# Second attention of a two-layer block: q, k, v projected as three products of rounded parts and remainders

### Which function is being tuned?

```python
x = x + _layernorm(_L0_attn_ref(_layernorm(x), w_qkv, w_out))
# second block, on _layernorm(x):  H = 16 heads, DH = 64
h = layernorm(x, ln_g, ln_b)
q = (h @ Wq).reshape(B, S, H, DH).transpose(0, 2, 1, 3)      # Wq, Wk, Wv: 128 x 1024
k = (h @ Wk).reshape(B, S, H, DH).transpose(0, 2, 1, 3)
v = (h @ Wv).reshape(B, S, H, DH).transpose(0, 2, 1, 3)
q = l2norm(q) * q_scale
k = l2norm(k) * k_scale
logits = jnp.where(causal, jnp.einsum('bhid,bhjd->bhij', q, k) * 10.0, NEG_INF)
out = jnp.einsum('bhij,bhjd->bhid', jax.nn.softmax(logits), v)
out = out.transpose(0, 2, 1, 3).reshape(B, S, H * DH) @ Wo
h = layernorm(out, ln_g, ln_b)
# gate softmax over 8 experts, gelu MLPs of width 512, weighted sum, layernorm
x = x + _layernorm(that)
```

### Which lines change?

Each of Wq, Wk and Wv is split once by GpSimd into an FP32R rounded part (`wqkv_hi`) and a remainder (`wqkv_lo`, in the place of the raw weights); `hT` is rounded to `hT_hi` by ScalarE and its remainder `hT_lo` is formed by GpSimd, once a batch. Each projection becomes three FP32R products, rounded by rounded, rounded by remainder and remainder by rounded, accumulated in PSUM. A v product now covers one half of the tokens for two pairs of heads (256 columns), where it covered all tokens of one pair in two groups of 128 columns. GpSimd's copy of the second layer norm's output moves one step later.

```diff
+        wqkv_hi = over("wqkv_hi", work_at, [P, 3, H2 * D2], F32R)
+        wqkv_lo = over("wqkv_lo", wqkvo_at, [P, 3, H2 * D2], F32R)
+        hT_hi, hT_lo = (over(f"hT_{n}", work_at + (3 * H2 * D2 + i * S) * 4, [P, S], F32R) for i, n in enumerate(("hi", "lo")))
...
+            def b_weight_parts():
+                pool.wait_ge(s_wb, 16 * 5)
+                pool.wait_ge(a_st, turn_of[NB - 3, "c", NP - 1] + 1)
+                for i in range(3):
+                    raw = wqkvo[:, i * H2 * D2:(i + 1) * H2 * D2]
+                    nc.gpsimd.tensor_tensor(wqkv_hi[:, i, :], raw, one[:, :].broadcast_to([P, H2 * D2]), ALU.mult).then_inc(b_w_hi, 1)
+                    pool.wait_ge(b_w_hi, i + 1)
+                    nc.gpsimd.tensor_tensor(wqkv_lo[:, i, :], raw, wqkv_hi[:, i, :].bitcast(F32), ALU.subtract).then_inc(b_w_lo, 1)
...
+            b_weight_parts()
             for n in (NB - 2, NB - 1):
                 a_norm_y(n)
...
-            def b_normalize(b, p, keep):
+            def b_normalize(b, p, keep, more):
                 for t in range(2):
+                    if more and p == NP - 3 and t == 1:
+                        b_low_hT(b + 1)
...
-                    if keep and p == 5 and t == 0:
+                    if keep and p == 6 and t == 0:
                         b_keep_input(b - 1)
...
+            def b_low_hT(b):
+                pool.wait_ge(b_hT_hi, b + 1)
+                nc.gpsimd.tensor_tensor(hT_lo[:, :], hT[:, :], hT_hi[:, :].bitcast(F32), ALU.subtract).then_inc(b_hT_lo, 1)
...
+            b_low_hT(0)
             for b in range(NB):
...
             def b_project_qk(b, p):
                 if p == 0:
-                    pe.wait_ge(b_hT, b + 1)
+                    pe.wait_ge(b_hT_lo, b + 1)
...
-                nc.tensor.matmul(QK2[p % 2][:, 0:S], wq_sb[:, w], hT[:, :], start=True, stop=True)
-                nc.tensor.matmul(QK2[p % 2][:, S:2 * S], wk_sb[:, w], hT[:, :], start=True, stop=True).then_inc(b_qk_ps, 1)
+                for a in range(2):
+                    dst = QK2[p % 2][:, a * S:(a + 1) * S]
+                    nc.tensor.matmul(dst, wqkv_hi[:, a, w], hT_hi[:, :], start=True, stop=False)
+                    nc.tensor.matmul(dst, wqkv_hi[:, a, w], hT_lo[:, :], start=False, stop=False)
+                    last = nc.tensor.matmul(dst, wqkv_lo[:, a, w], hT_hi[:, :], start=False, stop=True)
+                last.then_inc(b_qk_ps, 1)
...
-                for i in range(ST):
-                    last = nc.tensor.matmul(OV2[:, S + i * P:S + (i + 1) * P], hT[:, i * P:(i + 1) * P],
-                                            wv_sb[:, p * P:(p + 1) * P], start=True, stop=True)
-                last.then_inc(b_v_ps, 1)
+                i, pairs = p % ST, slice(p // ST * S, (p // ST + 1) * S)
+                dst, tokens = OV2[:, S:2 * S], slice(i * P, (i + 1) * P)
...
+                nc.tensor.matmul(dst, hT_hi[:, tokens], wqkv_hi[:, 2, pairs], start=True, stop=False)
+                nc.tensor.matmul(dst, hT_lo[:, tokens], wqkv_hi[:, 2, pairs], start=False, stop=False)
+                nc.tensor.matmul(dst, hT_hi[:, tokens], wqkv_lo[:, 2, pairs], start=False, stop=True).then_inc(b_v_ps, 1)
...
+            pe.wait_ge(b_w_lo, 3)
             b_turn_x(0, True)
...
                 nc.scalar.activation(hT[:, :], N2[:, 0:S], ACT.Identity, bias=vcols[:, R_B:R_B + 1],
-                                     scale=vcols[:, R_G:R_G + 1]).then_inc(b_hT, 1)
+                                     scale=vcols[:, R_G:R_G + 1])
+                nc.scalar.activation(hT_hi[:, :], N2[:, 0:S], ACT.Identity, bias=vcols[:, R_B:R_B + 1],
+                                     scale=vcols[:, R_G:R_G + 1]).then_inc(b_hT_hi, 1)
...
-                nc.scalar.copy(vpair[:, p % 8, :, :], OV2[:, S:2 * S].rearrange("p (j d) -> p j d", j=ST)).then_inc(b_v, 1)
+                q = p // ST * ST
+                nc.scalar.copy(vpair[:, q:q + ST, p % ST, :], OV2[:, S:2 * S].rearrange("p (q d) -> p q d", q=ST)).then_inc(b_v, 1)
```

More of the change, by code:

```diff
@@ L210, in sandwich_kernel @@
         a_mv, a_lnv, a_rstd = ({i: sem(f"a_{n}{i}") for i in (0, 2)} for n in ("mv", "lnv", "rstd"))
-        b_xh, b_hT_ps, b_hT, b_qk_ps, b_sq, b_n_ps, b_ln, b_rr, b_k, b_v_ps, b_v = (
-            sem("b_" + n) for n in ("xh", "hT_ps", "hT", "qk_ps", "sq", "n_ps", "ln", "rr", "k", "v_ps", "v"))
+        b_xh, b_hT_ps, b_qk_ps, b_sq, b_n_ps, b_ln, b_rr, b_k, b_v_ps, b_v = (
+            sem("b_" + n) for n in ("xh", "hT_ps", "qk_ps", "sq", "n_ps", "ln", "rr", "k", "v_ps", "v"))
         b_s, b_m, b_exp, b_rec, b_pn, b_t, b_pT, b_pv, b_oT, b_y, b_link = (
             sem("b_" + n) for n in ("s", "m", "exp", "rec", "pn", "t", "pT", "pv", "oT", "y", "link"))
+        b_w_hi, b_w_lo, b_hT_hi, b_hT_lo = (sem("b_" + n) for n in ("w_hi", "w_lo", "hT_hi", "hT_lo"))
         b_mv, b_lnv, b_rstd = ([sem(f"b_{n}{i}") for i in range(3)] for n in ("mv", "lnv", "rstd"))
@@ L437, in c_result @@
                     "p (i d) -> p i d", i=CT), ALU.add).then_inc(c_fin, 1)
+            b_low_hT(0)
             for b in range(NB):
                 for p in range(NP):
-                    b_normalize(b, p, b > 0)
+                    b_normalize(b, p, b > 0, b < NB - 1)
                     if p in (2, 4):
@@ L710, in b_project_v @@
                     pe.wait_ge(b_v, p)
-                for i in range(ST):
-                    last = nc.tensor.matmul(OV2[:, S + i * P:S + (i + 1) * P], hT[:, i * P:(i + 1) * P],
-                                            wv_sb[:, p * P:(p + 1) * P], start=True, stop=True)
-                last.then_inc(b_v_ps, 1)
+                i, pairs = p % ST, slice(p // ST * S, (p // ST + 1) * S)
+                dst, tokens = OV2[:, S:2 * S], slice(i * P, (i + 1) * P)
+                if p == 0:
+                    pe.wait_ge(b_hT_lo, b + 1)
+                nc.tensor.matmul(dst, hT_hi[:, tokens], wqkv_hi[:, 2, pairs], start=True, stop=False)
+                nc.tensor.matmul(dst, hT_lo[:, tokens], wqkv_hi[:, 2, pairs], start=False, stop=False)
+                nc.tensor.matmul(dst, hT_hi[:, tokens], wqkv_lo[:, 2, pairs], start=False, stop=True).then_inc(b_v_ps, 1)
             def b_norms(b, p, start, after_x):
                 if after_x:
-                    pe.wait_ge(b_hT, b + 2)
+                    pe.wait_ge(b_hT_hi, b + 2)
                 pe.wait_ge(b_sq, b * NP + (p + 1))
```

### What did one profiled run look like?

The page is one execution under the profiler, slowest core; times in us unless marked ns, Lnnn a source line. Parts: engine busy times, 40 slices in busy tenths (PEclk is TensorE's granted clock), DMA queues, the critical chain, the costliest instruction groups (busy, mean ns, idle before and its releaser), DMA issues.

```text
span 1404.1 us, 28613 instructions
## 1 busy us (share of the span) xinstructions
PE 1330.2 (95%) x9030; PEld 926.9 (66%) x9030; DVE 1026.8 (73%) x3961; ACT 1079.6 (77%) x2690; POOL 451.8 (32%) x557
## 2 busy tenths in 40 slices
PE   4999999979999999999999999999799999999994
PEld 2566666546666666666666666666587877787773
DVE  4788888737777777776776777676357788878886
ACT  2688888769888888888888888887487777777772
POOL 2122332124333343333333333333122233323323
PEclk8799999999999999999999999999799999999997
DMA  2000000020000000000000000000041212111200
GB/s 68 4 4 4 4 4 4 4 76 9 9 7 0 7 7 8 7 0 7 7 7 7 0 7 7 7 0 1 5 105 43 56 39 60 51 55 39 59 23 16
DMA packets 26626, 29.20 MB, mean 21 GB/s; under 512 B 2044, under 2 KB 16950, under 8 KB 26550
## 3 DMA queue, kind: packets, MB, share of 16 engines
q1 hardware_dynamic: 26550, 28.22, 7.3%
HBM read 25.46 MB, written 2.23 MB: 20 GB/s over the span
## 4 chain that ended last, share of the span: by engine, by line
PE 88%; DVE 6%; ACT 3%; issue 2%; POOL 1%; DMA 0%; POOLq 0%; SPq 0%; DVEq 0%; ACTq 0%
PE twin L847 11%; PE twin L858 10%; PE bank L722 8%; PE bank L752 7%; PE twin L742 7%; PE bank L712 6%; PE bank L612 5%; PE twin L765 4%; PE twin L703 4%; PE twin L733 4%; PE twin L704 4%; PE twin L731 4%; PE twin L551 4%; PE twin L545 3%; PE bank L619 1%
## 5 line engine op out<-in xcount | busy, mean ns | idle before, releaser
L400 POOL TENSOR_TENSOR shared<-shared,rblk 128x384 f32<-128x384 f32 x256 | 211.9, 828 | 436.3 <-DVE rblk L1315 436.3
L1099 ACT ACTIVATE twin<-twin,vcols 128x512 f32<-128x512 f32 x256 | 171.5, 670 | 83.7 <-PE twin L847 82.0
L1404 DVE TENSOR_TENSOR hid_lo<-twin,hid_hi 128x512 fp32r<-128x512 f32 x256 | 166.3, 686 | 64.5 <-ACT hid_hi L1106 59.6
L1175 DVE TENSOR_REDUCE nm<-twin 128x4 f32<-128x1024 f32 x128 | 156.8, 1225 | 51.5 <-PE twin L545 45.0
L1320 DVE COPY shared<-twin 128x384 f32<-128x384 f32 x256 | 142.2, 556 | 35.4 <-PE twin L742 35.3
L422 POOL TENSOR_TENSOR khat<-khat,rr 128x512 f32<-128x512 f32 x56 | 72.7, 1298 | 263.9 <-DVE rr L1421 263.9
L1106 ACT CAST hid_hi<-twin 128x512 fp32r<-128x512 f32 x256 | 147.6, 614 | 0.0
L949 ACT ACTIVATE hTres<-twin 128x1024 f32<-128x1024 f32 x128 | 131.7, 1030 | 19.5 <-PE twin L551 19.2
L742 PE MATMUL twin<-ident,shared 128*128 128x128 f32 x768 | 133.6, 283 | 3.2 <-POOL shared L400 1.8
L722 PE MATMUL bank<-sq,blockones 128*128 128x512 f32 x256 | 134.2, 606 | 2.1 <-ACT sq L1015 2.0
L1305 DVE CUSTOM_DVE_ANT_0 shared<-twin,causal 128x128 f32<-128x128 f32 x256 | 73.4, 287 | 76.6 <-issue 76.6
(11 more groups left out here) (165 smaller groups left out, 3127.9 us busy)
## 6 DMA issues: line engine op xcount, KB each, us to landing
work<-gates_t SPq DMA_DIRECT2D x64, 256.0 KB, 3.3
fin<-in_L_ffn_w SPq DMA_DIRECT2D x16, 256.0 KB, 2.8
xres<-in_L_attn_x SPq DMA_DIRECT2D x4, 512.0 KB, 6.0
out<-fin SPq DMA_DIRECT2D x8, 256.0 KB, 2.4
stk<-nmT SPq DMA_DIRECT2D x64, 8.0 KB
wqkvo<-in_L_ffn_Wq SPq DMA_DIRECT2D x1, 512.0 KB, 4.4
wqkvo<-in_L_ffn_Wk SPq DMA_DIRECT2D x1, 512.0 KB, 6.1
wqkvo<-in_L_ffn_Wv SPq DMA_DIRECT2D x1, 512.0 KB, 5.2
```

Source lines behind the costliest of these rows:

```text
L400: nc.gpsimd.tensor_tensor(pr, pr, rblk[:, p % 2, t, :].unsqueeze(2).broadcast_to([P, 3, P]), ALU.mult).then_inc(b_pn, 1)
L1099: nc.scalar.activation(HB[c][:, :], HB[c][:, :], ACT.Gelu_apprx_tanh, bias=vcols[:, b1_at:b1_at + 1], scale=1.0).then_inc(c_gelu, 1)
L1175: nc.vector.tensor_reduce(dst, SR[:, :].rearrange("p (t i s) -> p t i s", t=2, i=ST), X_AXIS, ALU.max, negate=True).then_inc(a_max, 1)
L1404: nc.vector.tensor_tensor(hid_lo[:, s % 2, c, :], HB[c][:, :], hid_hi[:, s % 2, c, :].bitcast(F32), ALU.subtract).then_inc(c_lo, 1)
```

### What were the times without the change?

| what | value |
|---|---|
| median of 3 runs (lowest to highest) | 1406.04 us (1405.92 to 1412.99) |
| the profiled execution: own time, span | 1405.86 us, 1404.1 us |
| busy over the span: PE, PEld, ACT, DVE, POOL | 1330.2, 926.9, 1079.6, 1026.8, 451.8 us |
| busy from 299 to 980 us (681 us): PE, ACT, DVE, POOL | 678.83, 563.20, 484.06, 249.29 us |
| granted TensorE clock from 299 to 980 us | 1.00 |
| chain that ended last, by engine | PE 88%, DVE 6%, ACT 3%, issue 2%, POOL 1% |
| load of Wo, the last of the second attention's weights: issued, time to landing | at 287.12 us, 6.9 us |
| first q, k projection of the second attention (L703) | at 298.83 us |

### What was predicted before the run?

TensorE was taken to bound the second attention's 128 steps. From 1406 us, 42 less for the steps, 3 more for the batch boundary and 17 more for the late start gave 1384 us, range 1362 to 1400.

### What happened to the run time?

The kernel needs nearly the same time, 0.45% less.

The changed kernel takes 1399.95 us, median of 14 runs (1396.56 to 1404.43), against 1407.19 us for the kernel before beside it. The ratio is 0.9955, with a 95% interval of 0.9943 to 0.9968: faster by 6.3 us (4.5 to 8.0). The forecast was 1384 us, 22 less than the 1406 us known then: the time lies at the very end of the forecast range (1362 to 1400), and the gain is under a third of the one forecast.

The account below looks back on a forecast made before the run.

Parts of the forecast that it names:

- The late start: Start of the second attention: weights split on GpSimd after Wo lands move the first projection from 298.8 to about 316, 17 us.
- The six splitting instructions: GpSimd before the second attention: six instructions of 1,024 columns split the weights, about 13.9 us.
- TensorE bounds the stage: Second attention, 299 to about 990 us: TensorE is busy practically throughout, so TensorE time taken out of a step shortens it.
- the gain of 0.33 us a step: Second attention's projections: about 0.33 us less in each step, 42 us over 128 steps.
- The price of a product: Projections on TensorE: FP32R products of 256 columns cost 0.108 us each, nine of them 0.97 us a step.
- The hand-overs to the next group: TensorE in each step of the second attention: some 0.2 of the projections' 1.51 us are hand-overs that stay.
- The 3 us allowed for the batch boundary: Second attention's batch boundary: ScalarE's extra rounding of hT and GpSimd's remainder lengthen it, 3 us allowed in the sum.
- The danger that the prediction named: Projections: 128-row weight loads hold products to 0.19 us, nine take 1.71, ending near 1449 us; chance of slower 0.09.

### Why was the prediction wrong?

The main cause of the measured outcome: the second attention's 128 steps gained only 20.6 us (680.2 to 659.6 us between the first and the last scores), where 42 were forecast, and a later start of the stage took 16.7 of them back, 13.3 through the split of the weights, which TensorE waits for, and the rest through hT's second pass and remainder and the landing of Wo. With the split alone added to the kernel before, the distance from the first attention's last outputs to the second attention's first scores grew by 13.3 us, and the time rose by 11.2 us to 1417.16. With the weights loaded and split early in the changed kernel, the distance from those outputs to the first projection fell from 21.7 to 8.6 us, and the kernel took 1391.13 us instead of 1399.95.

- The late start was forecast as 17 us, and held: 16.7 measured. The six splitting instructions took 12.8 us for the estimated 13.9, and GpSimd's last two norms of y and hT's first remainder stood behind them, as forecast.
- That TensorE bounds the stage, and that time taken from its products shortens a step, held in five of the eight steps of a batch: 0.24 us each.
- **The step that failed is the gain of 0.33 us a step, 42 us in all.** It had two faults. The first is the size of the gain where nothing waits: 0.24 us, which is 11 us less over 128 steps. The price of a product, 0.108 us, was taken from the first attention's scores, of 24 rows each. In the projections a product follows the last by 0.119 us, nine of them 0.1 us more than reckoned. The hand-overs to the next group, put at 0.2 us without a row, came to 0.27; and the turning of the probabilities between the groups, which the sum left out, gave back 0.08 (0.33 to 0.25). The number of rows does not set the price: taking the projections over 32 rows instead of 128 left the distance at 0.117 us. The quick scores start two at a time, 0.004 us apart, in different quarters of the array's rows; 0.108 us is half a pair, and the projections, which use all rows, have no such pairs. The trace before had a better row, the experts' FP32R products of 128 rows and 512 columns, which start 0.23 us apart, half of which is 0.115:

```profile
1101.28 0.39 PE L847 MATMUL twin<-hc_hi,w_hi 128*128 128x512 f32 x1
1101.51 0.39 PE L847 MATMUL twin<-hc_lo,w_hi 128*128 128x512 f32 x1
```

- The second fault is that every step was given the full gain. With TensorE quicker, three steps of a batch came to wait for ScalarE: steps 0 and 3, where a reciprocal root stood ahead of the squares that TensorE sums next, gained only 0.08 us, and step 5, where hT is read twice from PSUM, grew by 0.07. Against the others that is 0.63 us a batch, 10 us in all. The 3 us allowed for the batch boundary stood against 5 in step 5; the 5 in steps 0 and 3 were not thought of. With the squares put first and hT read once from PSUM these steps fell to 4.59, 4.59 and 5.25 us, and the kernel took 1388.76 us.
- The danger that the prediction named, a full weight load holding a product to 0.19 us, did not come: in the changed kernel the products inside a group start 0.12 us apart, though their weight loads of 128 rows take 0.19 us each.

In the two profiled executions -20.6 and +16.7, with +3.4 up to the first attention's last outputs and -2.3 after the last scores, make, but for rounding, the difference of the spans, -2.7; the last two are the same code at a differing clock. The medians differ by 6.3 us (4.5 to 8.0), and the profiled execution of the changed kernel, 1403.19 us, was 3.2 above its median. What the clock did in the stretches of the other executions no trace shows, so the 2.4 us between -3.9, the change's own two terms, and -6.3 stay open.

### What carries over to other kernels?

Take the price of an instruction from a row with the same rows and columns in the same place of the array, and by the distance of starts; a form that packs the array differently is another price. When the bounding engine gets quicker, look in each step of the period for what arrives just in time for it, not at the other engines' busy shares: ScalarE was busy 571 of the 660 us between the first and the last scores of the changed kernel, and three steps of eight waited for it, which a change of its order mended. And a preparation done once must be put where its engine idles and its data is there, or it stands in the open: the split took 13.3 of the 20.6 us gained.

### What was unexpected in the hardware?

- TensorE's granted clock falls from 1.00 to 0.50, the 1.2 GHz level, near the end of the first attention, at another time in each trace, and also while TensorE works. It was 0.50 from 264.7 to 271.5 us and from 298.9 to 302.3 in the kernel before, and from 268.9 to 272.3 and 299.6 to 323.5 us in the changed one, where TensorE stood still from 299.7 to 314.3. With the weights loaded early it was 0.50 from 278.1 to 315.7 us: TensorE had been busy for 6.0 of the 6.7 us before, and was for 25.5 of the 32 us from 280 to 312. With ScalarE's order changed and the weights loaded late it was 0.50 from 280.6 to 324.9 us. There sixteen products of the first attention took 1.94 us, and 1.07 at the full clock; its last outputs were turned at 302.06 and 304.45 us in these two traces, and at 297.07 in the changed kernel's.
- Products of 24 or 26 rows in different quarters of the array's rows start 0.004 us apart; products of 32 rows in the same quarter start 0.117 us apart, as those of 128 rows do with 0.119.
- Products over 32 rows between products over 128 rows cost more than they save: 0.21 and 0.48 us at the hand-overs instead of 0.12 and 0.25, a step of 4.92 us instead of 4.59.
